# Row maxima of the layer-1 attention heads: small blocks two and four to a PSUM bank, the next group's first two taken earlier

## The chip, the cores and the metric

One core of a Trainium2 chip runs the kernel as one program. The metric is the device time of an execution in microseconds. The kernel before was run three times; its median is 2721.14 us.

## What is computed

Two transformer layers with adaptive layer norms work on 8 sequences of 512 tokens and 128 features. The change lies in the attention of layer 1, which has 16 query/key heads of 8 features (two of them make one differential head) and a causal mask:

```python
q = (x @ Wq.T).reshape(B, S, 2 * H, hd).transpose(0, 2, 1, 3) * scaling
k = (x @ Wk.T).reshape(B, S, 2 * H, hd).transpose(0, 2, 1, 3)
v = (x @ Wv.T).reshape(B, S, H, 2 * hd).transpose(0, 2, 1, 3)
scores = jnp.nan_to_num(jnp.einsum('bhqd,bhkd->bhqk', q, k))
attn = jax.nn.softmax(scores + causal, axis=-1).reshape(B, H, 2, S, S)
w = attn[:, :, 0] - lam * attn[:, :, 1]
o = jnp.einsum('bhqk,bhkd->bhqd', w, v)
```

The softmax needs the largest allowed score of each row before it takes the exponentials. Those maxima are what the change rearranges.

## The kernel before, in words

The program runs through stages with a barrier between them: setup, projections, layer-0 heads, feed-forward with experts, layer-1 heads (the functions h1_sp, h1_t, h1_v and h1_a, lines 1862 to 2091) and a tail. The change touches only h1_t (PE) and h1_v (VectorE).

The 128 pairs of sequence and head are worked in 32 groups of four heads (GH = 4). The 512 rows and columns are cut into NB = 4 blocks of 128, so a group has 16 units. For each group:

- *Maxima.* Unit m of the 16 is one head h and one block of rows ib. PE (max_unit, line 1948) multiplies 128 query rows with the (ib + 1) * 128 allowed key columns into one of a ring of three PSUM banks (max0, max1, maxdiag). VectorE (row_maxima, line 2023) adds the causal mask and takes the row maximum in one instruction, and a second small one (read accumulator) stores it. A bank is free for unit m + 3 when VectorE has counted up h1_max_used.
- *Negation.* When the 16 are done, VectorE copies them into a padded tile (line 2030), PE turns them with four matmuls (turn_maxima, line 1955) into the ring's next bank (turn_bank1), and VectorE negates them (line 2033) and copies them into four extra rows of the query tile (line 2037). So the score matmul of the exponentials subtracts the maximum by itself.
- *Exponentials.* exp unit u is key block jb = u // 4 and head u % 4. PE writes the scores (line 1966) and adds the mask of the diagonal block (line 1968) into one of four banks; ScalarE takes the exponential (line 2084). PE waits before exp 0 for the copy of line 2037, and before exp u for ScalarE's exp u - 4.
- *Values.* When the four heads of a key block are done, PE multiplies with the values (values, line 1978) and sums over the four key blocks in the bank outsum. ScalarE copies the sums to SBUF (line 2074), and SyncE stores them and loads the inputs of the group four ahead.

Every engine has its own queue and works in order. The order on PE is written out by hand in group(): while the exps of group g run at steps s = 0 to 15, the maxima of group g + 1 are issued ahead of them, two at even steps and one at odd ones, all 16 by step 10, and the turn follows exp 11. values(g - 1, 3) comes at step 2, values(g, 0), (g, 1) and (g, 2) at steps 6, 10 and 14, each behind its exp. ScalarE copies the sums of group g - 1 between exps 5 and 6, and values(g, 0) waits for that copy. VectorE goes through the 16 maxima of group g + 1, the pad, the negation and the copy, and then starts with group g + 2. Four groups are written out, 24 run in a loop of four groups a turn (six turns, five back edges), four are written out again. Waits in the loop compare with values that registers hold; VectorE computes one in a register for every maximum (due_at, line 1904).

Of the kernel before, what the change touches and what calls it, by code (L numbers as in the profile page):

```python
# [30 lines left out]
ALU = mybir.AluOpType  # L31
ACT = mybir.ActivationFunctionType
AX_X = mybir.AxisListType.X

P = 128
# [3 lines left out]
NB = S // P  # L39
HG = 4  # L40
GH = 4
# [31 lines left out]
def build(nc, a, out):  # L73
    with ExitStack() as ctx:
# [29 lines left out]
        identb = sb("identb", [P, P], BF16)  # L104
# [1787 lines left out]
        h1_stored = Count("h1_stored")  # L1892
        UNITS = NB * GH

        exp_ring1, max_ring1 = bank[0:4], bank[4:7]
        turn_bank1 = max_ring1[UNITS % MAX_BANKS]

        def due_at(queue, count, value):

            due = count.at(value)  # L1900
            if isinstance(due, int):
                return due
            reg = queue.alloc_register()
            queue.reg_mov(reg, due)
            return queue.snap(reg)
# [30 lines left out]
        def h1_t(pe):  # L1936
            def max_unit(n, k, r, m):

                h, ib = m // NB, m % NB
                dst = max_ring1[m % MAX_BANKS]  # L1940
                if m == 0:
                    pe.wait_ge(h1_loaded[k].sem, h1_loaded[k].at(48 * (r + 1)))
                if m == 1:
                    pe.wait_ge(h1_negated.sem, h1_negated.at(n))
                else:
                    pe.wait_ge(h1_max_used.sem, h1_max_used.at(UNITS * n + (m - 2 if m > 2 else -m // 2)))
                i0, w = ib * P, (ib + 1) * P
                nc.tensor.matmul(dst[:, 0:w], q_h1[k][0:KP, h, i0:w], k_h1[k][0:KP, h, 0:w], start=True, stop=True  # L1948
                                 ).then_inc(h1_max_ready.sem, 1)

            def turn_maxima(n):

                pe.wait_ge(h1_padded.sem, h1_padded.at(n + 1))
                for ib in range(NB):
                    mm = nc.tensor.matmul(turn_bank1[:, ib * P:(ib + 1) * P], max_pad1[:, ib, :], identb[:, :],  # L1955
                                          start=True, stop=True)
                mm.then_inc(h1_turned.sem, 1)

            def exp_unit(g, k, u):

                jb, h = u // GH, u % GH
                dst, j0 = exp_ring1[u % EXP_BANKS], (u // GH) * P
                if u == 0:
                    pe.wait_ge(h1_neg_max.sem, h1_neg_max.at(g + 1))
                pe.wait_ge(h1_exp_used.sem, h1_exp_used.at(UNITS * g + u - EXP_BANKS + 1))
                nc.tensor.matmul(dst[:, j0:S], k_h1[k][:, h, j0:j0 + P], q_h1[k][:, h, j0:S], start=True, stop=False,  # L1966
                                 skip_group_check=True)
                nc.tensor.matmul(dst[:, j0:j0 + P], identb[:, :], mask_t_low, start=False, stop=True,  # L1968
                                 skip_group_check=True).then_inc(h1_exp_ready.sem, 1)

            def values(g, k, jb):

                pe.wait_ge(h1_exp_used.sem, h1_exp_used.at(UNITS * g + GH * (jb + 1)))
                if jb == 0:
                    pe.wait_ge(h1_copied.sem, h1_copied.at(g))
                j0 = jb * P
                for h in range(GH):
                    mm = nc.tensor.matmul(out_bank[32 * h:32 * h + 32, j0:S], val_h1[k][:, jb, h, :],  # L1978
                                          prob_h1[jb][:, h, :], start=(jb == 0), stop=(jb == NB - 1),
                                          skip_group_check=True)  # L1980
                mm.then_inc(h1_pv_done.sem, 1)

            def group(g, k, r, first=False):
                ahead = following(g, k, r)
                m = 0
                for s in range(UNITS):
                    if ahead is not None:
                        for _ in range(min(2 - s % 2, UNITS - m)):
                            max_unit(*ahead, m)
                            m += 1  # L1990
                    exp_unit(g, k, s)
                    if s == 2 and not first:
                        values(g - 1, (k - 1) % H1_BUFS, NB - 1)
                    if s % GH == 2 and s > GH:
                        values(g, k, s // GH - 1)
                    if s == 11 and ahead is not None:
                        turn_maxima(ahead[0])

            pe.wait_ge(h1_init, H1_INIT)
            for m in range(UNITS):  # L2000
                max_unit(0, 0, 0, m)
            turn_maxima(0)
            for k in range(H1_BUFS):
                group(k, k, 0, first=(k == 0))
            with pe.Fori(1, NG // H1_BUFS - 1) as r:
                for k in range(H1_BUFS):
                    group(H1_BUFS * r + k, k, r)
            r = NG // H1_BUFS - 1
            for k in range(H1_BUFS):
                group(H1_BUFS * r + k, k, r)  # L2010
            values(NG - 1, H1_BUFS - 1, NB - 1)

        def h1_v(v):
            ve = nc.vector

            def row_maxima(n, h):
                for ib in range(NB):
                    m = h * NB + ib
                    w, src = (ib + 1) * P, max_ring1[m % MAX_BANKS]
                    due = due_at(v, h1_max_ready, UNITS * n + m + 1)  # L2020
                    v.wait_ge(h1_init, H1_INIT)
                    v.wait_ge(h1_max_ready.sem, due)
                    ve.tensor_tensor_reduce(out=junk_h1[m % MAX_BANKS][:, 0:w], in0=src[:, 0:w], in1=mask_main[:, NB - 1, S - w:S],  # L2023
                                            scale=1.0, scalar=-3.0e38, op0=ALU.add, op1=ALU.max,
                                            accum_out=row_max1[:, h, ib:ib + 1]).then_inc(h1_max_used.sem, 1)

            def negatives(n, k):

                v.wait_ge(h1_max_used.sem, h1_max_used.at(UNITS * (n + 1)))
                ve.tensor_copy(max_pad1[:, :, KP:KP + GH].rearrange("p t h -> p h t"), row_max1[:, :, :]).then_inc(h1_padded.sem, 1)  # L2030
                v.wait_ge(h1_turned.sem, h1_turned.at(n + 1))
                v.wait_ge(h1_neg_max.sem, h1_neg_max.at(n))
                ve.tensor_scalar(neg_max1[KP:KP + GH, :], turn_bank1[KP:KP + GH, :], -1.0, None,  # L2033
                                 ALU.mult).then_inc(h1_negated.sem, 1)
                v.wait_ge(h1_negated.sem, h1_negated.at(n + 1))
                v.wait_ge(h1_exp_ready.sem, h1_exp_ready.at(UNITS * (n - 1) + 1))
                ve.tensor_copy(q_h1[k][KP:KP + GH, :, :], neg_max1[KP:KP + GH, :].unsqueeze(1).broadcast_to([GH, GH, S])  # L2037
                               ).then_inc(h1_neg_max.sem, 1)

            def group(g, k, r, first=False):  # L2040
                ahead = following(g, k, r)
                if ahead is not None:
                    row_maxima(ahead[0], 0)
                if ahead is not None:
                    for h in range(1, GH):
                        row_maxima(ahead[0], h)
                    negatives(ahead[0], ahead[1])

            ve.memset(max_pad1[:, :, :], 0.0).then_inc(h1_init, 1)
            for k in range(H1_BUFS):  # L2050
                ve.memset(q_h1[k][:, :, :], 0.0).then_inc(h1_init, 1)
                ve.memset(k_h1[k][:, :, :], 0.0).then_inc(h1_init, 1)
            v.wait_ge(h1_init, 1 + 2 * H1_BUFS)
            for k in range(H1_BUFS):
                for h in range(GH):
                    ve.tensor_copy(k_h1[k][KP:KP + GH, h, :],
                                   identb[KP:KP + GH, KP + h:KP + h + 1].broadcast_to([GH, S])).then_inc(h1_init, 1)
            for h in range(GH):
                row_maxima(0, h)
            negatives(0, 0)  # L2060
            for k in range(H1_BUFS):
                group(k, k, 0, first=(k == 0))
            with v.Fori(1, NG // H1_BUFS - 1) as r:
                for k in range(H1_BUFS):
                    group(H1_BUFS * r + k, k, r)
            r = NG // H1_BUFS - 1
            for k in range(H1_BUFS):
                group(H1_BUFS * r + k, k, r)
# [501 lines left out]
```

## Time and profile before

| | us |
|---|---|
| runs | 2721.14, 2724.25, 2719.38 |
| median | 2721.14 |
| profiled execution, its own time | 2716.87 |
| its span, from the first to the last instruction | 2715.1 |
| mean granted clock of TensorE | 0.867 of full |

Times in the profile count from the start of the span. PE is TensorE's matmul queue, PEld its weight loads, DVE VectorE, ACT ScalarE, POOL GpSimd, SP SyncE. In a timeline a row has the start, the length, the engine, the line of the kernel, the operation, what it writes and reads, and the shape; a bracket gives the engine's idle time just before it and what ended it. "issue" stands for time in which the engine waited for nothing that the profile shows. A matmul's length holds more than its pitch: the next one can start before it ends. The clock is granted at one of two levels, 1.2 or 2.4 GHz, and shown as 0.5 or 1.0 of full, or as the mean over a stretch.

### The profile page before, as it was taken

The numbers are of one execution on the slowest core, as the hardware profiler recorded it, in microseconds if no ns is written. First come the engines' busy times: TensorE is split into PE (matmuls) and PEld (weight loads), VectorE is DVE, ScalarE is ACT, GpSimd is POOL, SyncE is SP. The second block draws the span as 40 slices with busy tenths as digits, with TensorE's granted clock in tenths as the row PEclk, the third lists the DMA queues.
The fourth block names the chain that finished last, engine by engine and source line by source line (L and its number), as shares of the span: only waits on it lengthen the run. The fifth ranks groups of instructions, "written<-read, shape, count | busy, mean of one in ns | idle before, by whom it ended". The sixth has DMA issues, their size and how long they took to land. (4 is left out here: it accounts for less than half of the span.)

```text
span 2715.1 us, 44434 instructions
## 1 busy us (share of the span) xinstructions
PE 1997.4 (74%) x12698; PEld 984.9 (36%) x12698; DVE 1857.1 (68%) x3898; ACT 1136.9 (42%) x2083; POOL 1047.9 (39%) x1101
## 2 busy tenths in 40 slices
PE   2645059999999999993777778777782888885666
PEld 1222015555555555552333233333330333332222
DVE  2644366776667676662889888988994777775763
ACT  1422004444444444552443434335341455554444
POOL 1333036766677677762335444535552000000000
PEclk9666559999999999996888888888896899998788
DMA  4344254555555555541111122112121333332120
GB/s 162 117 146 155 89 89 93 120 105 114 104 111 113 102 110 105 115 84 41 53 57 72 46 73 92 36 62 95 39 74 43 91 77 77 82 81 64 59 70 24
DMA packets 159959, 233.69 MB, mean 86 GB/s; under 512 B 21708, under 2 KB 97366, under 8 KB 158358
## 3 DMA queue, kind: packets, MB, share of 16 engines
q1 hardware_dynamic: 159766, 231.45, 33.6%
q8 instruction: 81, 1.33, 0.2%
q14 instruction: 112, 0.92, 0.1%
HBM read 121.31 MB, written 76.20 MB: 73 GB/s over the span
## 5 line engine op out<-in xcount | busy, mean ns | idle before, releaser
L1103 DVE CUSTOM_DVE_ANT_0 junk<-exp,mask_main 128x512 bf16<-128x512 f32 x320 | 212.9, 687 | 187.5 <-PE exp L975 152.8
L1262 ACT ACTIVATE prob<-max 128x512 f32<-128x512 f32 x320 | 187.3, 597 | 279.7 <-PE max L998 276.9
L1644 POOL TENSOR_TENSOR hid_lo<-hid,hid_hi 128x512 bf16<-128x512 f32 x160 | 206.9, 1295 | 211.1 <-DVE hid_hi L1525 211.1
L1761 PE MATMUL max<-hid_hi,down_hi 128*128 128x512 bf16 x320 | 149.1, 466 | 138.8 <-POOL hid_lo L1644 138.8
L1528 DVE TENSOR_TENSOR hid_lo<-hid,hid_hi 128x512 bf16<-128x512 f32 x160 | 243.3, 1521 | 5.5
L1168 POOL TENSOR_TENSOR a_full<-rot_c,rot_s 128x512 f32<-128x512 f32 x128 | 161.2, 1270 | 187.4 <-DVE rot_s L1091 186.8
L998 PE MATMUL max<-qx,kt 113*128 113x128 bf16 (+1 forms) x1184 | 216.7, 242 | 0.0
L996 PE MATMUL max<-kx,tx 128*128 128x128 bf16 (+1 forms) x1184 | 215.7, 243 | 0.0
L1525 DVE CAST hid_hi<-hid 128x512 bf16<-128x512 f32 x320 | 187.7, 624 | 19.5 <-ACT hid L1686 18.9
L425 ACT ACTIVATE ln_squared<-ln_centered 128x512 f32<-128x512 f32 x48 | 30.2, 630 | 389.3 <-DVE ln_centered L442 389.3
L2023 DVE CUSTOM_DVE_ANT_0 junk_h<-max,mask_main 128x256 bf16<-128x256 f32 (+3 forms) x352 | 159.9, 482 | 28.0 <-issue 17.7
L1686 ACT ACTIVATE hid<-exp,up_b 128x512 f32<-128x512 f32 x160 | 103.7, 686 | 168.5 <-PE exp L1737 168.2
L1262 ACT ACTIVATE prob<-expdiag 128x512 f32<-128x512 f32 x192 | 115.7, 603 | 138.3 <-PE expdiag L998 138.2
L1652 POOL TENSOR_TENSOR moe<-moe,term 128x512 f32<-128x512 f32 x64 | 86.7, 1355 | 207.1 <-DVE term L1542 197.9
L1200 POOL TENSOR_TENSOR prob<-prob,prob_diag 128x512 f32<-128x512 f32 x128 | 162.4, 1269 | 10.7
L1103 DVE CUSTOM_DVE_ANT_0 junk<-expdiag,mask_main 128x512 bf16<-128x512 f32 x192 | 131.5, 685 | 43.6 <-PE expdiag L975 43.6
L2084 ACT ACTIVATE prob_h<-expdiag 128x512 f32<-128x512 f32 (+3 forms) x256 | 112.1, 439 | 102.2 <-PE expdiag L1968 101.8
L944 PE MATMUL exp<-qvs,wps 96*128 96x512 bf16 x192 | 75.6, 406 | 100.9 <-DMA wps<-ws_d 85.5
L1762 PE MATMUL max<-hid_hi,down_lo 128*128 128x512 bf16 x320 | 148.0, 462 | 0.0
L1763 PE MATMUL max<-hid_lo,down_hi 128*128 128x512 bf16 x320 | 145.7, 455 | 0.0
L1032 PE MATMUL maxdiag<-prob,val 128*32 128x512 f32 x1024 | 136.4, 604 | 11.4 <-POOL prob L1200 11.2
L2084 ACT ACTIVATE prob_h<-exp 128x512 f32<-128x512 f32 (+3 forms) x256 | 101.9, 435 | 97.8 <-PE exp L1968 93.9
(317 smaller groups left out, 5249.8 us busy)
## 6 DMA issues: line engine op xcount, KB each, us to landing
kt<-ks_d SPq DMA_DIRECT2D x32, 576.0 KB, 8.4
vx_d<-vx SPq DMA_DIRECT2D x16, 1024.0 KB, 4.9
qx<-a_hi SPq DMA_DIRECT2D x128, 128.0 KB, 4.2
o_d<-out_sb SPq DMA_DIRECT2D x64, 256.0 KB, 2.1
w_all<-w_d SPq DMA_DIRECT2D x8, 2048.0 KB, 7.1
qs_d<-part_q SPq DMA_DIRECT2D x96, 128.0 KB
ks_d<-part_k SPq DMA_DIRECT2D x96, 128.0 KB
qx<-qs_d SPq DMA_DIRECT2D x32, 384.0 KB, 4.9
```

The lines of the kernel that those rows point to most:

```text
L996: nc.tensor.matmul(dst[:, cols], tx[:, c0:c0 + P], kx[k][:, h, f, a0:a1], start=start, stop=False, skip_group_check=True)
L998: return nc.tensor.matmul(dst[:, cols], kt3[k][0:MAX_ROW + 1, (UP if up else LOW)[f], h, j0:j0 + P], qx[k][0:MAX_ROW + 1, up, h, i_lo:i_hi ...
L1103: ve.tensor_tensor_reduce(out=junk[ring][:, :], in0=src[:, :], in1=mask_main[:, ib, :], scale=1.0, scalar=-3.0e38, op0=ALU.add, op1=ALU.ma ...
L1168: eng.tensor_tensor(a_full[:, h], rot_c[h % 2][:, :], rot_s[h % 2][:, :], ALU.add).then_inc(h0_added.sem, 1)
L1200: eng.tensor_tensor(blk, blk, dia, ALU.add).then_inc(h0_cut.sem, 1)
L1262: nc.scalar.activation(prob[(k + jb) % 3][:, h, :], exp_ring[((GH + 1) * jb + h) % 3][:, :], ACT.Exp, scale=SCALE).then_inc(h0_exp_used.se ...
L1525: ve.tensor_copy(hid_hi[i % 2][:, c, :], hid[i % 2][:, c, :]).then_inc(hid_split_v.sem, 1)
L1528: ve.tensor_tensor(hid_lo[i % 2][:, c, :], hid[i % 2][:, c, :], hid_hi[i % 2][:, c, :], ALU.subtract).then_inc(hid_split_v.sem, 1)
L1644: nc.gpsimd.tensor_tensor(hid_lo[i % 2][:, c, :], hid[i % 2][:, c, :], hid_hi[i % 2][:, c, :], ALU.subtract).then_inc(hid_split_g.sem, 1)
L1761: nc.tensor.matmul(out_ap, w_hi, hi, start=(c == 0 and i != 1), stop=False)
L2023: ve.tensor_tensor_reduce(out=junk_h1[m % MAX_BANKS][:, 0:w], in0=src[:, 0:w], in1=mask_main[:, NB - 1, S - w:S], scale=1.0, scalar=-3.0e3 ...
L2084: nc.scalar.activation(prob_h1[jb][:, h, :], exp_ring1[u % EXP_BANKS][:, jb * P:S], ACT.Exp, scale=SCALE).then_inc(h1_exp_used.sem, 1)
```

## The change

The group's 16 maxima become 11. The four heads of row block 0 (128 columns each) share one bank and one instruction on VectorE; row block 1 (256 columns) goes two heads to a bank; row blocks 2 and 3 stay one head each. In the shared ones PE adds the causal mask itself, with one more matmul of the identity with the mask, and VectorE runs a plain reduce over the three-dimensional view. The order on PE is a table (MAX1_IN): units 2 to 10 of the next group at steps 0 to 10 with at most one a step, the turn ahead of exp 13, and units 0 and 1 of the next group but one at steps 14 and 15. VectorE takes these two after the pad and ahead of the negation. The turn's bank is now that of ring place 11 % 3 = 2 (maxdiag), so unit 2 is the one that waits for the negation.

```diff
+        MAXIMA = [(0, 0, GH)] + [(1, x, 2) for x in range(0, GH, 2)] + [(ib, x, 1) for ib in range(2, NB) for x in range(GH)]
+        N_MAX1 = len(MAXIMA)
+        EARLY = 2
+        MAX1_IN = {0: (2,), 1: (3,), 2: (4,), 3: (5,), 4: (6,), 5: (7,), 7: (8,), 8: (9,), 10: (10,), 14: (0,), 15: (1,)}
+        TURN1_IN = 13
-        turn_bank1 = max_ring1[UNITS % MAX_BANKS]
+        turn_bank1 = max_ring1[N_MAX1 % MAX_BANKS]
...
-                if m == 1:
+                if m == EARLY:
                     pe.wait_ge(h1_negated.sem, h1_negated.at(n))
                 else:
-                    pe.wait_ge(h1_max_used.sem, h1_max_used.at(UNITS * n + (m - 2 if m > 2 else -m // 2)))
+                    pe.wait_ge(h1_max_used.sem, h1_max_used.at(N_MAX1 * n + m - (1 if m < EARLY else 2)))
                 i0, w = ib * P, (ib + 1) * P
-                nc.tensor.matmul(dst[:, 0:w], q_h1[k][0:KP, h, i0:w], k_h1[k][0:KP, h, 0:w], start=True, stop=True
-                                 ).then_inc(h1_max_ready.sem, 1)
+                for x in range(heads):
+                    mm = nc.tensor.matmul(dst[:, x * w:(x + 1) * w], q_h1[k][0:KP, h0 + x, i0:w], k_h1[k][0:KP, h0 + x, 0:w],
+                                          start=(x == 0), stop=(heads == 1), skip_group_check=True)
+                if heads > 1:
+                    mm = nc.tensor.matmul(dst[:, 0:heads * w].rearrange("p (x n) -> p x n", x=heads)[:, :, i0:w], identb[:, :],
+                                          mask_low.unsqueeze(1).broadcast_to([P, heads, P]), start=False, stop=True,
+                                          skip_group_check=True)
+                mm.then_inc(h1_max_ready.sem, 1)
...
             def group(g, k, r, first=False):
                 ahead = following(g, k, r)
+                after = following(*ahead) if ahead is not None else None
                 for s in range(UNITS):
-                    if ahead is not None:
-                        for _ in range(min(2 - s % 2, UNITS - m)):
-                            max_unit(*ahead, m)
-                            m += 1
+                    for m in MAX1_IN.get(s, ()):
+                        target = after if m < EARLY else ahead
+                        if target is not None:
+                            max_unit(*target, m)
+                    if s == TURN1_IN and ahead is not None:
+                        turn_maxima(ahead[0])
                     exp_unit(g, k, s)
...
-                    if s == 11 and ahead is not None:
-                        turn_maxima(ahead[0])
...
+            def maximum(n, m):
+                ib, h0, heads = MAXIMA[m]
+                w, src = (ib + 1) * P, max_ring1[m % MAX_BANKS]
+                if heads > 1:
+                    v.wait_ge(h1_max_ready.sem, h1_max_ready.at(N_MAX1 * n + m + 1))
+                    ve.tensor_reduce(row_max1[:, h0:h0 + heads, ib], src[:, 0:heads * w].rearrange("p (x j) -> p x j", x=heads),
+                                     AX_X, ALU.max).then_inc(h1_max_used.sem, 1)
+                else:
...
             def group(g, k, r, first=False):
                 ahead = following(g, k, r)
+                after = following(*ahead) if ahead is not None else None
                 if ahead is not None:
-                    row_maxima(ahead[0], 0)
+                    for m in range(EARLY, N_MAX1):
+                        maximum(ahead[0], m)
+                    pad(ahead[0])
+                if after is not None:
+                    for m in range(EARLY):
+                        maximum(after[0], m)
                 if ahead is not None:
-                    for h in range(1, GH):
-                        row_maxima(ahead[0], h)
                     negatives(ahead[0], ahead[1])
```

pad() is the first half of the old negatives(): the copy of the maxima into the padded tile, with its wait. Ahead of the loop PE and VectorE now work through the 11 maxima of group 0, the turn or pad, and units 0 and 1 of group 1.

## Rows read from the trace of the kernel before

**Rows 1.** The page's first table: busy us (share of the span) and instructions.

```profile
PE 1997.4 (74%) x12698; PEld 984.9 (36%) x12698; DVE 1857.1 (68%) x3898; ACT 1136.9 (42%) x2083; POOL 1047.9 (39%) x1101
```

**Rows 2.** Line 2037: count, shortest/median/longest in ns, first and last start.

```profile
L2037 DVE COPY q_h<-neg_max x32: 690/690/692, 2118.3 to 2476.1; 4x2048 bf16<-4x2048 bf16 x32
```

**Rows 3.** Timeline of one usual group, from its exp 0 to the next.

```profile
2244.00 0.39 PE L1966 MATMUL exp<-q_h,k_h 100*128 100x512 bf16 x1 [0.28 <-DVE q_h L2037]
...
2247.68 0.59 ACT L2074 COPY out_sb<-outsum 128x512 f32<-128x512 f32 x1
...
2248.41 1.06 PE L1978 MATMUL outsum<-prob_h,val_h 128*32 128x512 f32 x8
...
2249.41 0.39 PE L1948 MATMUL maxdiag<-k_h,q_h 96*128 96x512 bf16 x1
...
2249.64 0.33 PE L1966 MATMUL expdiag<-q_h,k_h 100*128 100x384 bf16 x1
...
2249.95 0.69 DVE L2023 CUSTOM_DVE_ANT_0 junk_h<-maxdiag,mask_main 128x512 bf16<-128x512 f32 x1 [1.07 <-PE maxdiag L1948]
...
2250.57 0.28 DVE L2023 CUSTOM_DVE_ANT_0 junk_h<-max,mask_main 128x128 bf16<-128x128 f32 x1
...
2251.53 0.85 PE L1978 MATMUL outsum<-prob_h,val_h 128*32 128x384 f32 x8
...
2252.32 0.28 PE L1966 MATMUL expdiag<-q_h,k_h 100*128 100x256 bf16 x1
...
2252.52 0.21 DVE L2030 CAST max_pad<-row_max 128x16 bf16<-128x16 f32 x1
...
2252.79 0.40 PE L1955 MATMUL max<-identb,max_pad 128*128 128x128 bf16 x4
...
2253.02 0.22 PE L1966 MATMUL exp<-q_h,k_h 100*128 100x128 bf16 x1
...
2253.22 0.70 DVE L2033 TENSOR_SCALAR neg_max<-max 4x512 bf16<-4x512 f32 x1 [0.49 <-PE max L1955]
...
2253.47 0.64 PE L1978 MATMUL outsum<-prob_h,val_h 128*32 128x256 f32 x8
...
2253.96 0.69 DVE L2037 COPY q_h<-neg_max 4x2048 bf16<-4x2048 bf16 x1
2254.04 0.23 PE L1966 MATMUL expdiag<-q_h,k_h 100*128 100x128 bf16 x1
...
2254.78 0.39 PE L1966 MATMUL exp<-q_h,k_h 100*128 100x512 bf16 x1 [0.29 <-DVE q_h L2037]
```

**Rows 4.** Back edge: timeline; DMA queues, 2206 to 2254, then feed-forward loop, 1590 to 1680.

```profile
2209.46 0.29 DVE L2023 CUSTOM_DVE_ANT_0 junk_h<-max,mask_main 128x128 bf16<-128x128 f32 x1 [2.82 <-issue]
...
2209.82 0.70 PE L1948 MATMUL max<-k_h,q_h 96*128 96x512 bf16 x2 [2.15 <-DVE row_max L2023]
...
q14 instruction: 5, 0.04, 0.3%
...
val_h<-vx_d SPq DMA_DIRECT2D x4, 256.0 KB, 3.9
...
DMA packets 3401, 4.32 MB, mean 48 GB/s; under 512 B 468, under 2 KB 2249, under 8 KB 3401
...
q1 hardware_dynamic: 3401, 4.32, 15.2%
```

**Rows 5.** Windows: us, PE, PEld, DVE, ACT, POOL busy (count), PEclk, DMA share, GB/s.

```profile
2243.99:2254.78 10.79, 9.61 (x84) 4.35 (x85) 8.70 (x35) 6.83 (x17) 0.00 (x0) 1.00 0.37 86
2206.78:2222.67 15.89, 12.73 (x84) 5.06 (x84) 8.86 (x36) 7.03 (x17) 0.00 (x0) 0.79 0.24 59
...
2206.10:2254.10 48.00, 41.56 (x338) 18.11 (x338) 35.10 (x141) 27.52 (x68) 0.00 (x0) 0.93 0.32 77
...
1583.70:1682.40 98.70, 77.36 (x285) 32.29 (x284) 84.78 (x113) 42.26 (x66) 45.77 (x35) 0.84 0.20 65
```

**Rows 6.** Groups by line and form, VectorE: busy us, mean ns, idle before.

```profile
L1107 DVE TENSOR_REDUCE row_max_diag<-exp 128x4 f32<-128x512 f32 x96 | 65.8, 686 | 1.6 <-PE exp L982 1.4
```

More of the change, by code:

```diff
@@ L1937, in max_unit @@
             def max_unit(n, k, r, m):
-                h, ib = m // NB, m % NB
+                ib, h0, heads = MAXIMA[m]
                 dst = max_ring1[m % MAX_BANKS]
@@ L1984, in group @@
                 ahead = following(g, k, r)
-                m = 0
+                after = following(*ahead) if ahead is not None else None
                 for s in range(UNITS):
-                    if ahead is not None:
-                        for _ in range(min(2 - s % 2, UNITS - m)):
-                            max_unit(*ahead, m)
-                            m += 1
+                    for m in MAX1_IN.get(s, ()):
[4 more added lines that the diff above has]
+                        turn_maxima(ahead[0])
                     exp_unit(g, k, s)
@@ L1995, in group @@
                         values(g, k, s // GH - 1)
-                    if s == 11 and ahead is not None:
-                        turn_maxima(ahead[0])
             pe.wait_ge(h1_init, H1_INIT)
-            for m in range(UNITS):
+            for m in range(N_MAX1):
                 max_unit(0, 0, 0, m)
             turn_maxima(0)
+            for m in range(EARLY):
+                max_unit(1, 1, 0, m)
             for k in range(H1_BUFS):
@@ L2014, in h1_v @@
             ve = nc.vector
[L2016 to L2020, printed above, removed]
+            def maximum(n, m):
+                ib, h0, heads = MAXIMA[m]
+                w, src = (ib + 1) * P, max_ring1[m % MAX_BANKS]
[4 more added lines that the diff above has]
+                else:
+                    due = due_at(v, h1_max_ready, N_MAX1 * n + m + 1)
                     v.wait_ge(h1_init, H1_INIT)
@@ L2024, in row_maxima, with pad @@
                                             scale=1.0, scalar=-3.0e38, op0=ALU.add, op1=ALU.max,
-                                            accum_out=row_max1[:, h, ib:ib + 1]).then_inc(h1_max_used.sem, 1)
+                                            accum_out=row_max1[:, h0, ib:ib + 1]).then_inc(h1_max_used.sem, 1)
+            def pad(n):
+                v.wait_ge(h1_max_used.sem, h1_max_used.at(N_MAX1 * (n + 1)))
+                ve.tensor_copy(max_pad1[:, :, KP:KP + GH].rearrange("p t h -> p h t"), row_max1[:, :, :]).then_inc(h1_padded.sem, 1)
             def negatives(n, k):
-                v.wait_ge(h1_max_used.sem, h1_max_used.at(UNITS * (n + 1)))
-                ve.tensor_copy(max_pad1[:, :, KP:KP + GH].rearrange("p t h -> p h t"), row_max1[:, :, :]).then_inc(h1_padded.sem, 1)
                 v.wait_ge(h1_turned.sem, h1_turned.at(n + 1))
@@ L2041, in group @@
                 ahead = following(g, k, r)
+                after = following(*ahead) if ahead is not None else None
                 if ahead is not None:
-                    row_maxima(ahead[0], 0)
+                    for m in range(EARLY, N_MAX1):
+                        maximum(ahead[0], m)
+                    pad(ahead[0])
+                if after is not None:
+                    for m in range(EARLY):
+                        maximum(after[0], m)
                 if ahead is not None:
-                    for h in range(1, GH):
-                        row_maxima(ahead[0], h)
                     negatives(ahead[0], ahead[1])
@@ L2057, in h1_v @@
                                    identb[KP:KP + GH, KP + h:KP + h + 1].broadcast_to([GH, S])).then_inc(h1_init, 1)
-            for h in range(GH):
-                row_maxima(0, h)
+            for m in range(N_MAX1):
+                maximum(0, m)
+            pad(0)
+            for m in range(EARLY):
+                maximum(1, m)
             negatives(0, 0)
```

## The prediction

> **What bounds the kernel now.** The table of engine shares comes first [rows 1]: no engine is full over the span (PE 74%, DVE 68%), so the stage has to be read by itself. Its clock is the copy that closes each group's chain on VectorE (line 2037), once for each of 32 groups, 2118.3 to 2476.1 us [rows 2]: 357.8 us for 31 steps, 11.54 each. The timeline shows that they are not alike. A usual step takes 10.78 us (exp of unit 0 at 2244.00, the next at 2254.78) [rows 3]; at the loop's back edge, which comes after every fourth group, it takes 15.89 (the stretch from 2206.78 to 2222.67, again from exp 0 to exp 0) [rows 5]. There are five back edges. 31 x 10.78 = 334.2, so what lies above the usual step is 23.6 us, and five times 5.1 = 25.6 explains it. I take 24.
>
> Inside a usual step two stretches decide [rows 3]. (a) Up to the end of values(0): ScalarE copies the sums of the group before only after exp 5 (2247.68 to 2248.27), values(0) waits for that (2248.41), and PE gets past it at 2249.41, which is 5.41 after exp 0. VectorE stands idle 1.07 us there, since the next maximum is queued on PE behind values(0). (b) The chain that releases the next group: pad 2252.52, turn 2252.79, negation 2253.22, copy 2253.96, exp 0 at 2254.78. It runs beside exps 12 to 15 and values(2) on PE (2253.02 to 2254.04 and a little), so PE idles only about 0.5 us ahead of exp 0. That overlap is what the change touches.
>
> At a back edge VectorE stands still for 2.82 us with "issue" as the reason, and PE, held by the three-bank ring, idles 2.15 us behind it; in that window queue 14 (instructions) brings five packets [rows 4]. After the idle time the granted clock falls: 0.79 as the mean of that step against 1.00 of a usual one [rows 5].
>
> **The change, part by part.**
>
> *Fewer instructions on VectorE.* The columns read stay 16 units' 5120; 4 blocks of 128 and 4 of 256 become three reads of 512. A plain reduce of 512 PSUM columns takes 686 ns [rows 6], and the masked 512 that it stands beside starts its successor after 0.62 (2249.95 to 2250.57) [rows 3]. At 0.62 per 512, and at the same slope, five instructions fewer are some 0.4 us for a group. It is worth nothing by itself: VectorE idles over 1 us in stretch (a), and behind it waits nobody.
>
> *Mask on PE.* Three mask matmuls add 512 + 256 + 256 columns. 512 columns take 0.23 (2249.41 to 2249.64), the turn's four times 128 also 0.23 (2252.79 to 2253.02) [rows 3], so 0.055 per 128 columns: 0.44 us for a group. That of unit 2 lies in PE's idle time ahead of exp 0; the other two (0.33) are on the path below.
>
> *Order.* Maxima 0 and 1 of the next group but one (m0', m1') leave PE at steps 14 and 15, and VectorE reduces both before the negation. So the negation, which waited only for the turn, now waits for PE to come to step 15. Behind it on VectorE is the copy; for the copy waits exp 0, and behind exp 0 everything on PE and all exps on ScalarE. PE's unit 2 waits for the negation too (it takes the turn's bank) but comes ahead of exp 0 and delays nothing. The turn moves from behind exp 11 to ahead of exp 13. No DMA moves; group inputs are asked for four groups ahead and land 3.9 us after issue [rows 4], so needing them two steps earlier costs nothing.
>
> I lay the new step out from exp 0 = 0. Up to 5.41 nothing changes: the copy of the sums stays behind exp 5. From there PE runs without waiting, because units 3 to 7 have long been issued and reduced: unit 8 and exp 7 0.23 + 0.22, unit 9 and exps 8, 9 0.22 + 0.17 + 0.17, unit 10 and exp 10 0.22 + 0.17, values(1) 0.09 + 0.78 (2251.53 to 2252.32), exps 11 and 12 0.17 + 0.12: 7.97. Unit 10 was issued at 6.42; 0.54 from issue to VectorE (2249.41 to 2249.95) and two pitches of 0.62 behind unit 8 put it at 7.2, the pad at 7.9, the turn at 8.16 (from pad to turn 0.27). Turn 0.23, exp 13 0.12, m0' 0.45, exp 14 and values(2) 0.21 + 0.57 (2253.47 to 2254.04): m1' begins at 9.74. Its mask matmul is issued at 9.96, lasts 0.11 and is seen 0.31 later: VectorE starts m1' at 10.40. Negation at 11.02, copy at 11.76 (2253.22 to 2253.96), exp 0 at 12.58 (2253.96 to 2254.78).
>
> So the usual step goes from 10.78 to **12.58, +1.80**. Thirty steps have a next group but one: +54. The last step loses some 0.5; the start trades a turn wait (0.49 in the usual step) and five instructions for two reductions, about nothing. Bounds: if PE no longer waited for the copy of the sums or for the pad, m1' would come 1.4 earlier and the step be 11.2 (+0.4); if m0' and m1' cost what a 512-column matmul shows as its own length (0.39) in place of its pitch (0.23), 12.9 (+2.1). I take 12.58, since the rows of stretch (a) are unchanged work in unchanged order.
>
> *The back edge.* In the feed-forward loop, whose body has fewer instructions on VectorE (113 busy ones against 141 [rows 5]; with register and semaphore instructions I count 241 against 286 in the trace), no instruction packet comes from 1590 to 1680 us, most of an iteration: all 3401 packets are queue 1's [rows 4]. Of the new body I count 45 a group (8 masked maxima of four, three reductions of two, and the rest), 183 in all. That is below the loop that does not stall, so I expect the back edge's 2.82 us and its clock loss to go: -24. Left in place it is 0.
>
> By the Trainium skill ("Runtime: NRT & Kernel Launch", Instruction fetch mechanics) a taken branch whose target lies outside a window of two pages forces a fetch before execution goes on. The packets here are of 8 KB, and if the new body lay over three of them, that rule would leave the stall where it is: a gain of 0, and a time 24 us longer than by the row. The trace does not agree with it for the feed-forward loop, which is longer and fetches nothing.
>
> *Clock.* PE now idles from 10.2 to 12.6 except for 0.33 of unit 2. At the back edge an idle 2.15 us was enough for the half clock (0.79) [rows 4, 5]; usual steps with 0.5 idle keep 1.00. No row shows what 2.1 us in two pieces do. A fall costs 5.1 less the stop of 2.8, 2.3 us. From none (0) to all 30 steps (+69); I take four falls, +9, since the new idle time is shorter than the old one and broken.
>
> Sum: +54 - 0.5 - 24 + 9 = **+39**. The profiled execution took 2716.87 (span 2715.1), so 2756; the median shown is 2721.14, 4 us above it, and against that I say **2760 us**.
>
> **The rivals.**
> - *The back edge still stalls* (its start is no longer held when the branch comes, or the body is longer than I count): 2784. For it, every back edge of this loop stalls today; against it the feed-forward loop [rows 4, 5]. Chance 0.10.
> - *Half clock in nearly every step*: +69 in place of +9, 2820. For it the fall after 2.15 us; against it that two bursts now cut the idle time. 0.08.
> - *The chain is no longer than before; faster.* PE reaches step 15 early because values(0) does not wait for the copy of the sums: the step is 11.2 to 11.4, 30 x 0.5 = +15 against -24, some 2712. It decides from a step of 11.55 downwards. For it: that wait is 1.2 us of the layout, and ScalarE has idle time ahead of exp 0. Against it: the copy's place behind exp 5 and the times of exps 0 to 5 don't change. 0.12.
>
> **How the numbers follow.** The forecast has 0.70; its own range is 2740 to 2780 (no fall to ten falls, step 12.3 to 12.9). Taking in the stalling back edge gives 2725 to 2792 and leaves out the half clock (0.08) and most of the faster case. A measurement of this kernel can tell about 0.2% (5 us). Faster by more needs the third rival: 0.11; within it the edge between that and the forecast: 0.05; slower 0.84.
>
> **What would show it.** Right: exp-0 distance 12.3 to 12.9; VectorE's negation preceded by a wait for PE's unit 1, not for the turn; ScalarE and PE idle over 2 us ahead of exp 0; no "issue" idle of 2.8 on VectorE and no packets in queue 14 at back edges. Wrong: steps under 11.55, values(0) without the wait for the copy, or five packets still coming at each back edge.

## The result, and the profile after

The changed kernel takes 2815.27 us (median of 4 runs, 2809.0 to 2816.99) against 2722.69 of the kernel before on the same chip (2719.38 to 2725.38): ratio 1.0336, 95% interval 1.0316 to 1.0357, slower by 92.6 us. The forecast was 2760 with a range of 2725 to 2792. The profiled execution took 2816.34 us, span 2814.6.

First the copy that closes each group's chain, as in [rows 2]; it is line 2057 now. Then windows of the changed kernel: the whole stretch from first to last copy, and some steps from copy to copy (columns as in [rows 5]).

```profile
L2057 DVE COPY q_h<-neg_max x32: 690/690/692, 2123.5 to 2573.0; 4x2048 bf16<-4x2048 bf16 x32
```

```profile
2123.50:2573.00 449.50, 370.25 (x2680) 165.80 (x2680) 264.21 (x681) 211.85 (x525) 0.00 (x0) 0.82 0.24 59
...
2136.72:2149.04 12.32, 9.71 (x87) 4.70 (x87) 8.29 (x22) 6.53 (x17) 0.00 (x0) 1.00 0.32 75
...
2223.38:2237.39 14.01, 11.26 (x88) 5.17 (x89) 8.56 (x22) 6.91 (x17) 0.00 (x0) 0.88 0.28 67
2237.39:2251.35 13.96, 11.25 (x88) 5.16 (x89) 8.47 (x22) 6.75 (x17) 0.00 (x0) 0.88 0.28 66
2251.35:2267.72 16.37, 13.85 (x88) 5.86 (x89) 8.70 (x23) 6.96 (x17) 0.00 (x0) 0.69 0.24 56
```

The stretch is 449.5 us against 357.8 [rows 2], 91.7 more; the two profiled executions differ by 99.5, and the other 8 us lie outside it (5.2 of them ahead of the first copy). One step, the second, runs at full clock and takes 12.32. From there to the end no step keeps its clock: after four steps that begin the pattern, two of about 14.0 at a mean of 0.88 and one of 16.4 at 0.69, over and over. The first step, at 0.79, has lost its clock in the kernel before too (0.70). The same view of the kernel before from first to last copy has VectorE busy 272.21 us (1086 instructions) and a clock of 0.95; so 405 instructions fewer save VectorE 8 us of work, and the clock falls to 0.82.

The timeline of that full-clock step and, from 2252.18 on, parts of a later step (columns as in [rows 3]):

```profile
2136.74 0.39 PE L1955 MATMUL maxdiag<-k_h,q_h 96*128 96x256 bf16 x2 [1.40 <-DVE neg_max L2053]
...
2137.46 0.39 PE L1978 MATMUL exp<-q_h,k_h 100*128 100x512 bf16 x1 [0.22 <-DVE q_h L2057]
...
2141.71 1.06 PE L1990 MATMUL outsum<-prob_h,val_h 128*32 128x512 f32 x8 [0.97 <-ACT out_sb L2101]
...
2145.21 0.21 DVE L2047 CAST max_pad<-row_max 128x16 bf16<-128x16 f32 x1
2145.47 0.40 PE L1967 MATMUL maxdiag<-identb,max_pad 128*128 128x128 bf16 x4
2146.46 0.69 DVE L2035 TENSOR_REDUCE row_max<-max 128x4 f32<-128x512 f32 x1 [1.05 <-PE max L1958]
2147.05 0.39 PE L1955 MATMUL max<-k_h,q_h 96*128 96x256 bf16 x2
2147.59 0.69 DVE L2035 TENSOR_REDUCE row_max<-max 128x2 f32<-128x512 f32 x1 [0.43 <-PE max L1958]
2148.31 0.70 DVE L2053 TENSOR_SCALAR neg_max<-maxdiag 4x512 bf16<-4x512 f32 x1
2149.04 0.69 DVE L2057 COPY q_h<-neg_max 4x2048 bf16<-4x2048 bf16 x1
2149.06 0.39 PE L1955 MATMUL maxdiag<-k_h,q_h 96*128 96x256 bf16 x2 [1.40 <-DVE neg_max L2053]
2149.79 0.61 PE L1978 MATMUL exp<-q_h,k_h 100*128 100x512 bf16 x1 [0.22 <-DVE q_h L2057]
...
2252.18 0.60 PE L1978 MATMUL exp<-q_h,k_h 100*128 100x512 bf16 x1 [0.40 <-DVE q_h L2057]
2252.93 0.60 ACT L2111 ACTIVATE prob_h<-exp 128x512 f32<-128x512 f32 x1 [2.74 <-PE exp L1980]
2253.00 0.63 PE L1978 MATMUL exp<-q_h,k_h 100*128 100x512 bf16 x1
...
2258.90 1.93 PE L1990 MATMUL outsum<-prob_h,val_h 128*32 128x512 f32 x8 [0.72 <-ACT out_sb L2101]
...
2261.51 0.69 DVE L2041 CUSTOM_DVE_ANT_0 junk_h<-maxdiag,mask_main 128x512 bf16<-128x512 f32 x1 [3.35 <-PE maxdiag L1955]
```

Read it from the pad down. The turn is issued at 2145.47 and the negation, which in [rows 3] followed the turn by 0.43, starts at 2148.31, 2.84 later. In between VectorE waits 1.05 for unit 0 of the next group but one and 0.43 for unit 1, both from PE, and reduces them. PE meanwhile idles 1.40 us, runs unit 2 (two heads of 256 columns and the mask), and idles 0.22 more in the bracket of exp 0. That exp already takes 0.61 in place of 0.39: the clock has fallen. The same two idle pieces, 1.40 and 0.22, stand at the start of the step (2136.74 and 2137.46), and there the clock stayed full for the 12.32 us that followed: the idle time alone doesn't settle in which step the clock falls first. In the later step the next exp takes 0.63 too, ScalarE had stood idle 2.74 us ahead of exp 0, the eight matmuls of values(0) take 1.93 against 1.06, and VectorE waits 3.35 for the maximum behind them. The stalls at the back edges are gone: no bracket of VectorE names "issue" there, and in 2190 to 2290 the kernel before shows ten packets of instructions, the changed one a single packet.

```profile
q14 instruction: 1, 0.01, 0.0%
```

### The profile page after: what moved, and what is told of

It reads as the page before. It is cut to its first block and busy times, and to the rows that moved or that the text cites. A ratio compares the mean times of both kernels' runs of the same rounds, so it can differ in the third digit from the quotient of the medians.

```text
span 2814.6 us, 43862 instructions
## 1 busy us (share of the span) xinstructions
PE 2040.3 (72%) x12690; PEld 1013.2 (36%) x12794; DVE 1850.3 (66%) x3482; ACT 1137.3 (40%) x2083; POOL 1049.3 (37%) x1101
## 5 line engine op out<-in xcount | busy, mean ns | idle before, releaser
L1761 PE MATMUL max<-hid_hi,down_hi 128*128 128x512 bf16 x302 | 139.8, 463 | 120.3 <-POOL hid_lo L1644 120.1
L1762 PE MATMUL max<-hid_hi,down_lo 128*128 128x512 bf16 x313 | 143.5, 458 | 24.8 <-POOL hid_lo L1644 24.3
L1955 PE MATMUL max<-k_h,q_h 96*128 96x128 bf16 (+3 forms) x384 | 114.4, 353 | 43.7 <-DMA val_h<-vx_d 43.6
```

Source lines behind the costliest of these rows:

```text
L1955: mm = nc.tensor.matmul(dst[:, x * w:(x + 1) * w], q_h1[k][0:KP, h0 + x, i0:w], k_h1[k][0:KP, h0 + x, 0:w], start=(x == 0), stop=(heads == ...
```

## The experiments

Times are medians; each ratio is against the kernel before on the same chip, with its 95% interval. Theory after the result: VectorE's new order makes the chain longer, and the idle PE it leaves drops the clock in nearly every step.

**Only VectorE's order.** The negation goes ahead of the two early maxima; PE's order stays.

```diff
                     pad(ahead[0])
+                    negatives(ahead[0], ahead[1])
                 if after is not None:
                     for m in range(EARLY):
                         maximum(after[0], m)
-                if ahead is not None:
-                    negatives(ahead[0], ahead[1])
```

> Only VectorE's order is turned round: the negation and its copy come ahead of the two early maxima, everything else as in the changed kernel. Theory (the two reductions ahead of the negation lengthen the chain, and the idle PE that they leave drops to half clock in every step): the chain ends at about 10.1 us after exp 0, PE itself at about 10.5, so a step of 10.4 to 10.8 at full clock, no stall at the back edges, a time of 2685 to 2700, below the kernel before. Rival (it is the mask matmuls and the shared banks that cost, the order is free): the time stays above 2790. Rival 2 (only the half clock costs and the chain is free): a step of 12.3 at full clock stays, 2745 to 2760.

Measured 2689.9 us, ratio 0.9894 [0.9875, 0.9914]; usual step 10.62. The window from first to last copy:

```profile
2119.45:2447.37 327.92, 298.38 (x2684) 149.10 (x2683) 248.61 (x683) 206.33 (x525) 0.00 (x0) 1.00 0.34 80
```

One swap takes 125 us from the changed kernel and brings it 1.1% below the one before. So the loss comes from what is queued ahead of the negation, and neither from the mask matmuls nor the merging.

**Only the merging.** Eleven maxima, nothing of the next group but one taken early.

```diff
-        MAX1_IN = {0: (2,), 1: (3,), 2: (4,), 3: (5,), 4: (6,), 5: (7,), 7: (8,), 8: (9,), 10: (10,), 14: (0,), 15: (1,)}
-        TURN1_IN = 13
+        MAX1_IN = {0: (0, 1), 1: (2,), 2: (3, 4), 3: (5,), 4: (6, 7), 5: (8,), 6: (9, 10)}
+        TURN1_IN = 12
```

> The 11 maxima with shared banks and PE's mask, but all of the next group and in the old manner: two at even steps and one at odd ones, all by step 6, turn behind exp 11, negation behind the turn, nothing of the next group but one. Theory: merging is good by itself; step 9.9 to 10.6, back edges without stall because the body on VectorE is short (about 180 instructions), full clock, a time of 2670 to 2695. Rival (merging is what costs): above 2722.

Measured 2677.82, ratio 0.9851 [0.9831, 0.9871], nearly all steps 10.16 to 10.21: the fastest version of the study, 42 us below the kernel before. The two early maxima bring nothing even in their harmless place (2689.9). The same window:

```profile
2119.01:2434.99 315.98, 305.17 (x2683) 147.74 (x2681) 245.83 (x682) 212.20 (x525) 0.00 (x0) 1.00 0.35 84
```

**PE kept busy.** The changed kernel, and needless matmuls into an exp bank that the next exp overwrites: six behind exp 15, one ahead of exp 0.

```diff
+                    if s == 0 and not first:
+                        nc.tensor.matmul(exp_ring1[0][:, :], identb[:, :], mask_main[:, 0, :], start=True, stop=True)
                     exp_unit(g, k, s)
...
+                if ahead is not None:
+                    pe.wait_ge(h1_exp_used.sem, h1_exp_used.at(UNITS * g + 13))
+                    for _ in range(6):
+                        nc.tensor.matmul(exp_ring1[0][:, :], identb[:, :], mask_main[:, 0, :], start=True, stop=True)
```

> The changed kernel with six matmuls of 512 columns (identity with the mask, into the exp bank of unit 0, which exp 0 overwrites) behind exp 15 and one ahead of exp 0; they compute nothing that is used. The chain on VectorE stays as it is, only PE's idle time is filled. Theory: granted clock 1.0 in the steps, step 12.3 to 12.6, time 2745 to 2765, so that some 55 to 70 of the 93 us are the clock and some 45 the chain less 24 for the back edges. Rival (the clock is a by-product and the time is lost elsewhere): within 1% of the changed kernel, 2790 or more.

Measured 2752.19, ratio 1.0122 [1.0101, 1.0143]; steps 12.32 to 12.58 but for the first and the last. The window from first to last copy:

```profile
2119.88:2504.94 385.06, 346.42 (x2860) 164.01 (x2891) 256.09 (x681) 201.87 (x525) 0.00 (x0) 0.99 0.28 69
```

The step is that of the changed kernel at full clock, and the clock is 0.99 instead of 0.82. More work on PE made the kernel 63 us faster (2815.3 - 2752.2; 60 if each is taken against the kernel before on its own chip, 64 by the two windows): that is the price of the clock. What is left, 32 us, is the chain less the back edges.

**How little holds the clock.** Two matmuls in place of the six (`range(2)`); the one ahead of exp 0 stays, so three in all.

> Two needless matmuls in place of six behind exp 15's four (the rest is the changed kernel); their results are overwritten. PE then has about 0.4 us more work in the step, and the idle stretches of 1.40 and 0.4 us ahead of exp 0 stay idle for the larger part. Theory that the clock falls because PE idles just ahead of exp 0, whatever little runs between: the usual step stays at 13.8 to 14.1, with every third near 16.3, granted clock 0.82 to 0.84 over the groups, 2805 to 2820 us. Rival, that the step of the changed kernel lies just over an edge and that a little work is enough: the step is 12.4 to 12.6 as with six, the granted clock over 0.93 over the groups, 2748 to 2765 us. A mixture of the two kinds of step lands between.

Measured 2751.89, ratio 1.0094 [1.0077, 1.0111] (beside it the kernel before took 2725.37); steps of 12.32 to 12.57 but for the first and the last, clock over the groups 0.99. The first theory fell and the rival held. PE around the end of a step (lines 2015 and 2006 are the needless matmuls; the first stands for two, as its two weight loads show, though only one matmul has a record):

```profile
2258.17 0.27 PE L1958 MATMUL max<-masks,identb 128*128 128x256 bf16 x1
...
2258.61 0.38 PE L2015 MATMUL exp<-mask_main,identb 128*128 128x512 bf16 x1
...
2259.96 0.39 PE L1955 MATMUL maxdiag<-k_h,q_h 96*128 96x256 bf16 x2 [0.97 <-DVE neg_max L2059]
2260.19 0.27 PE L1958 MATMUL maxdiag<-masks,identb 128*128 128x256 bf16 x1
2260.30 0.38 PE L2006 MATMUL exp<-mask_main,identb 128*128 128x512 bf16 x1
...
2260.86 0.39 PE L1978 MATMUL exp<-q_h,k_h 100*128 100x512 bf16 x1 [0.19 <-DVE q_h L2063]
```

An idle 0.97 by the records, some 0.75 if the matmul without one is given a pitch of 0.23 (an estimate), and an idle 0.19 keep the clock at 1.00 in every step but the first. In the changed kernel 1.40 and 0.22, in the loop 1.40 and 0.40, cost it in every step from the third on. Only in every third step, the long one, has the clock fallen by exp 0 (0.60 at 2252.18); in the other two exp 0 still runs at 0.39 to 0.45 (2268.54, 2238.22) and the clock falls within 0.8 us behind it. No run lies between the two kernels, and which of the three matmuls holds the clock was not tried.

**The same reductions earlier on PE.** Units 0 and 1 of the next group but one at steps 11 and 12, VectorE's order as in the change. The wait keeps the pad's tile ordered.

```diff
-        MAX1_IN = {...; 10: (10,), 14: (0,), 15: (1,)}
+        MAX1_IN = {...; 10: (10,), 11: (0,), 12: (1,)}
...
+                    v.wait_ge(h1_padded.sem, h1_padded.at(after[0]))
```

> VectorE keeps the changed order (both early maxima ahead of the negation, with one more wait for the pad), but PE issues them at steps 11 and 12 in place of 14 and 15, ahead of the turn at 13. Theory: what costs is that step 15 releases the negation; issued earlier, the two reductions fall into the turn's wait, the step is 11.0 to 11.4, PE idles under 1 us and keeps its clock, time 2705 to 2725. Rival (two reductions ahead of the negation cost their own length wherever they are issued): step at least 12, time above 2750.

Measured 2709.19, ratio 0.9968 [0.9956, 0.998], steps 11.06 to 11.16. With the wait for PE's steps 14 and 15 gone, the two reductions still stand between pad and negation: the step is 0.9 above that of the kernel with only the merging.

**The back edge by itself.** The kernel before with VectorE's loop written out, six times four groups.

```diff
-            with v.Fori(1, NG // H1_BUFS - 1) as r:
+            for r in range(1, NG // H1_BUFS):
```

> The kernel before with VectorE's loop over the 24 middle groups written out, so that VectorE takes no back edge; PE, ScalarE and SyncE keep their loops, and every computing instruction is the same. Theory (the long fourth steps are VectorE's code coming in again after a taken branch): the five long steps become usual ones, 10.6 to 10.8, five packets of queue 14 at each back edge go, time 22 to 27 us below the kernel before. Rival (the long steps belong to PE's loop or to the waits): they stay, within 5 us of the kernel before.

Measured 2695.73, ratio 0.9904 [0.9888, 0.9921]: 24.3 us below, steps 10.56 to 10.95 behind the first and no long one. Its copies:

```profile
L2037 DVE COPY q_h<-neg_max x32: 690/691/692, 2120.8 to 2452.2; 4x2048 bf16<-4x2048 bf16 x32
```

**Length of the loop's body.** Needless waits, satisfied since long, behind the pad of the merged kernel: 15 a group (body 210 instructions of VectorE, from 182) or 53 (body 286, that of the kernel before). Two waits go into one instruction: 26 instructions a group more for the 53.

```diff
                     pad(ahead[0])
+                    for _ in range(15):
+                        v.wait_ge(h1_init, H1_INIT)
```

> merge_only with 15 needless waits in each group on VectorE behind the pad (they find their semaphore long risen); the loop body grows from 182 to 210 instructions. Theory (a body of up to about 240 instructions is still held): no long step, time within 5 us of merge_only, 2675 to 2685.

> merge_only with 53 needless waits in each group on VectorE, where it idles for the turn; two waits make one instruction, and the body has 286 instructions, as many as in the kernel before. Theory (it is the size of the body that brings the stall): the stop of about 2.8 us and some packets of queue 14 come back at the five back edges, those steps are 13 to 16 us, the others stay at 10.2 to 10.4, time 2692 to 2712. Rival (the stall is due to something else in the old body): steps alike, time within 6 us of merge_only.

With 15: 2680.87, ratio 0.9849 [0.9832, 0.9866], steps 10.17 to 10.27, no long one. With 53: 2715.29, ratio 0.9983 [0.9973, 0.9992], five long steps of 13.79 to 15.06. Timeline with 53, two back edges and a usual step between them, and the instruction queue in 2190 to 2290:

```profile
2206.62 1.29 DVE L2033 TENSOR_REDUCE row_max<-max 128x4 f32<-128x512 f32 x2 [2.48 <-issue]
...
2224.36 0.21 DVE L2045 CAST max_pad<-row_max 128x16 bf16<-128x16 f32 x1
...
2226.16 0.38 PE L1967 MATMUL maxdiag<-identb,max_pad 128*128 128x128 bf16 x4
...
2227.07 0.70 DVE L2051 TENSOR_SCALAR neg_max<-maxdiag 4x512 bf16<-4x512 f32 x1 [2.50 <-PE maxdiag L1967]
...
2252.78 1.29 DVE L2033 TENSOR_REDUCE row_max<-max 128x4 f32<-128x512 f32 x2 [2.51 <-issue]
```

```profile
q14 instruction: 10, 0.08, 0.3%
```

The stall and its five packets an iteration are back as in [rows 4], at the length where the kernel before has them, with different work in the body. The time missed its expected 2692 to 2712, since usual steps also grew, to 10.66, and to 11.0 ahead of each back edge. From the turn (2226.16) to the negation (2227.07) it takes 0.91, where the merged kernel without waits takes 0.42 (2260.53 to 2260.95 below). The bracket names PE, but the turn was over by then, so the 26 wait instructions fill the 2.50: about 0.1 us each (2.50 / 26, an estimate), more than the 2.01 that VectorE idles there without them.

**Two tries to go below the merged kernel.** First units 1, 4 and 7 moved a step later, so that only unit 0 stays ahead of exp 0, and the turn from step 12 to 11; then the turn alone.

```diff
-        MAX1_IN = {0: (0, 1), 1: (2,), 2: (3, 4), 3: (5,), 4: (6, 7), 5: (8,), 6: (9, 10)}
-        TURN1_IN = 12
+        MAX1_IN = {0: (0,), 1: (1, 2), 2: (3,), 3: (4, 5), 4: (6,), 5: (7, 8), 6: (9, 10)}
+        TURN1_IN = 11
```

> merge_only with the turn one step earlier (behind exp 10) and only unit 0 of the next group ahead of exp 0, units 1 and 2 behind it. Theory (in merge_only exp 0 comes right behind two units that PE issues ahead of it, and the copy ends no earlier): both ends move up by 0.3 to 0.4, step 9.7 to 9.9, time 2660 to 2670, the best of all. Rival (PE's later units hold values(0) and the pad back by as much): step 10.1 to 10.3, time as merge_only.

> The eleven merged maxima alone, nothing of the next group but one taken early, and the turn one step of PE's order earlier (step 11 in place of 12); units 0 and 1 stay ahead of exp 0, which the run that also moved units did not do. Theory, that the end of the group's chain on VectorE is set by the last maximum and the turn: the step falls from 10.17 to 10.20 to 9.7 to 9.9, 2662 to 2672 us. Rival, that PE's own order behind exp 0 sets the step by now: the step stays at 10.1 to 10.4, 2674 to 2690 us.

Both lost a little: 2688.56, ratio 0.9878 [0.9862, 0.9895], and 2685.61, ratio 0.986 [0.9839, 0.9881]; steps 10.3 to 10.5 in both. In both the theory fell. Exp 11, the turn, and ScalarE's idle time ahead of exp 11, first merged only, then with the turn alone moved:

```profile
2260.35 0.28 PE L1978 MATMUL expdiag<-q_h,k_h 100*128 100x256 bf16 x1
...
2260.53 0.38 PE L1967 MATMUL maxdiag<-identb,max_pad 128*128 128x128 bf16 x4
...
2260.73 0.38 ACT L2104 ACTIVATE prob_h<-expdiag 128x256 f32<-128x256 f32 x1 [0.39 <-PE expdiag L1980]
...
2260.95 0.70 DVE L2051 TENSOR_SCALAR neg_max<-maxdiag 4x512 bf16<-4x512 f32 x1 [2.01 <-PE maxdiag L1967]
```

```profile
2260.55 0.40 PE L1967 MATMUL maxdiag<-identb,max_pad 128*128 128x128 bf16 x4
2260.78 0.27 PE L1978 MATMUL expdiag<-q_h,k_h 100*128 100x256 bf16 x1
...
2261.15 0.38 ACT L2104 ACTIVATE prob_h<-expdiag 128x256 f32<-128x256 f32 x1 [0.61 <-PE expdiag L1980]
```

Exp 11 now stands behind the turn's 0.23, ScalarE waits 0.61 for it in place of 0.39, and what follows on PE is later by as much: the step's growth of 0.2. The negation had slack in the merged kernel, whose PE is busy 9.78 of 10.16 us in a step at full clock:

```profile
2251.62:2261.78 10.16, 9.78 (x88) 4.69 (x87) 7.92 (x22) 6.88 (x17) 0.00 (x0) 1.00 0.39 90
```

## Why the prediction was right and wrong

*The chain: its mechanism right, its size with luck.* Forecast from exp 0: end of values(0) 5.41, pad 7.9, turn 8.16, m1' on PE 9.74 and on VectorE 10.40, negation 11.02, copy 11.76, exp 0 12.58. The full-clock step shows 5.25 (2142.71), 7.75, 8.01, 9.59, 10.13, 10.85, 11.58, 12.33. The forecast is 0.25 too long: 0.16 up to the end of values(0), 0.12 from the last unit's matmul to VectorE and 0.07 from the copy to exp 0, less 0.10 since that reduction's pitch is 0.72 (2147.59 to 2148.31) and not 0.62. So this step is 1.55 above 10.78 and not 1.80. But in the loop the step is longer again, 12.4 to 12.6 when PE is kept busy (the changed kernel's bracket of exp 0 is 0.40 there against 0.22), and 10.78 was the longest of the usual steps before; three of four take 10.66. From the kernel before without its loop to the changed kernel kept busy, both without stalls and at full clock but for the first step, the stretch from first to last copy grows from 331.4 us to 385.1: 53.7 for the chain, beside the +54 of the forecast, as these misses cancel. PE's idle time ahead of exp 0, forecast at over 2 us, is 1.6 to 1.8. That the negation waits for unit 1 and not for the turn stands in the brackets; that this order alone is the cause of the loss is shown by the swap.

*The back edge: right.* -24 was taken; the kernel before without its loop measures -24.3, and the changed kernel shows no stall there. Length is the cause: 182 and 210 instructions pass, 286 stall with other work in the body. The Trainium skill ("Runtime: NRT & Kernel Launch", Instruction fetch mechanics) has a taken branch wait for a fetch when its target lies outside a two-page window. For the body of 286 the trace agrees: five packets and 2.5 us at each back edge. Over how many packets the shorter bodies lie, no row shows, so the 24 us are taken from the runs.

*The clock: wrong.* The step that failed is the term "I take four falls, +9, since the new idle time is shorter than the old one and broken". No row stood behind the number four. All steps from the third to the last, 29 of them, lost their clock, and the needless matmuls price that at 63 us. The upper bound that stood beside the term, 30 falls at 2.3 each for +69, was nearly the case: the price of one fall was about right as a mean (63 / 29 = 2.2; some 1.5 in the steps of 14.0 and 3.9 in those of 16.4, against 12.5), their number was not. This was the second rival, 2820 us at a chance of 0.08; the kernel took 2815. The reason given against it, that bursts cut the idle time, has its answer in the rows: the burst of one unit between 1.40 and 0.22 or 0.40 idle did not keep the clock, but for the first time that it stood there. Three matmuls more did; that they did it by cutting the idle stretches is argued, not shown.

The forecast with the clock term as measured: +54 - 0.5 - 24 + 63 = +92.5; measured 92.6. The 63 is sure to some 3 us, so that the two agree so closely is luck.

*Merging worth nothing by itself: not so.* Merged alone, without a stall, the kernel takes 2677.8 (steps of 10.2), and the kernel before without its stall 2695.7 (10.66). The 18 us between them are the merging together with its PE order; the two were not taken apart.

*The other rivals.* Neither the stalling back edge nor the faster case came true: values(0) still waits 0.97 for the copy of the sums.

## What to carry to other kernels

Work put ahead of a chain's release on an in-order engine costs the wait for its producer too: look up where the producer stands in its own queue. When a change opens idle time on TensorE, price the clock for every repetition, since what happens in one step tends to happen in all, and give that case its weight. Where idle time can't be removed, a few needless matmuls can be worth more than they cost; better is an order that leaves next to none, as the merged version has (PE busy 9.78 of 10.16 us).

## What the runs showed of the hardware

An idle 1.40 and 0.22 to 0.41 us with 0.5 us of matmuls between halved TensorE's clock in 29 steps one after another, though not the first time; 0.97 and 0.19 with three matmuls more kept it. Steps that lose the clock aren't alike: means of 0.88, 0.88 and 0.69 in turn, 14.0, 14.0 and 16.4 us; in the long one the clock has fallen by exp 0 and in the others it falls behind it, and why they alternate stays open. A loop body of 286 instructions on VectorE stalled 2.3 to 2.8 us at its back edges, and bodies of 182, 210 and 241 did not. A wait that is long satisfied is not free on VectorE: 26 instructions of them fill 2.50 us, and the profile's bracket puts that time down to another engine.
